# The merged edge loop of the second graph layer: qkv projections grouped in pairs, evacuated by VectorE

### What does this kernel compute?

```python
# N = 1250 nodes, 40000 edges (sorted by destination), 4 heads of 64
msg = xl[src] + xr[dst]
act = where(msg > 0, msg, 0.2 * msg)
e = einsum('ehd,hd->eh', act, att)
m = segment_max(e, dst)
p = exp(e - m[dst])
denom = segment_sum(p, dst)
out = segment_sum((p / denom[dst])[..., None] * xl[src], dst)
...
# the linear attention, D = 1024, reads the same normalized x
q, k, v = split(x @ W_qkv)
q = elu(q) + 1.0
k = elu(k) + 1.0
```

### Which lines change?

The projections of k and v are taken two tiles of 125 nodes at a time, so a chunk has 16 units in 20 steps: q in steps 0 to 2 and 4 to 6, k in 8 to 12, v in 14 to 18, none in 3, 7, 13 and 19. Both halves of a unit stand behind the score spread, and a k or v unit fills 512 columns of bank 2. VectorE now copies the bank out, once, in the step after the unit, between the one-hot and the scores; ScalarE works on that copy (negative part and Exp, in a buffer of its own); VectorE joins the parts with one maximum-and-add, one step later still. The stores take two tiles at a time. The two matmuls that open banks 0 and 1 ahead of the one-hot gather have 4 columns instead of 512. The moments at which weights are loaded and split move by a step.

```diff
--- before.py
+++ after.py
@@ -42,7 +42,6 @@
 UN = 5
 KR = 6
 GS = NQ // NC
-TWICE = [2, 1, 1, 2, 1, 2, 1, 2, 1, 1, 2, 1, 2, 1]
 FCH = [(0, 500), (500, 500), (1000, 250)]
 RCH = [(0, 418), (418, 416), (834, 416)]
 NEXP = 16
@@ -1978,26 +1977,26 @@
                     for v in (stage_r[0], stage_r[1], more_r)]
             pos = [0]
 
-            units_at = [[("q", j, s % 3)] for j in range(2) for s in range(3)]
-            tokens = iter([("k", 2, t) for t in range(NT)] + [("v", 3, t) for t in range(NT)])
-            units_at += [[next(tokens) for _ in range(n)] for n in TWICE]
-            units, first_of, elu_no = [], [], {}
-            for us in units_at:
-                first_of.append(len(units))
-                for x in us:
-                    if x[0] != "v":
-                        elu_no[len(units)] = len(elu_no)
-                    units.append(x)
+            units, unit_of = [], {}
+            for s in range(GS):
+                if s in (3, 7, 13, 19):
+                    continue
+                unit_of[s] = len(units)
+                if s < 7:
+                    units.append(("q", s // 4, s % 4))
+                else:
+                    units.append(("k", 2, 2 * (s - 8)) if s < 13 else ("v", 3, 2 * (s - 14)))
+            elu_no = {n: n for n, x in enumerate(units) if x[0] != "v"}
             NU, NL = len(units), len(elu_no)
             slot_ends = [max(i for i, x in enumerate(units) if x[1] == j) + 1 for j in range(4)]
-            SPLIT_AT = {18: 0, 2: 1, 5: 2, 11: 3}
+            SPLIT_AT = {18: 0, 2: 1, 6: 2, 12: 3}
 
             def unit_at(n):
 
                 what, j, t = units[n]
                 if what == "q":
                     return slice(0, 128), RCH[t][1]
-                return slice(0, P), CW
+                return slice(0, P), 2 * CW
 
             def w_slot(j, of, ks=slice(0, KR)):
                 return ring_k((s0 + j) % 2, KD, 128 if j < 2 else CW, of)[:, ks]
@@ -2014,7 +2013,9 @@
                 return of[0:parts, a:a + n]
 
             acc = inC(NW * PW).rearrange("p (w n) -> p w n", w=NW)
-            ub = [inC(2 * 418) for _ in range(2)]
+            ub = [inC(2 * CW) for _ in range(2)]
+            rest = UN * 4 * XW + 2 * KR * CW
+            ue = [bigB[:, rest + i * 2 * CW:rest + (i + 1) * 2 * CW] for i in range(2)]
             xg = bigB[0:P, 0:UN * 4 * XW]
             xg5 = xg.rearrange("p (k g h n) -> p k g h n", k=UN, g=4, h=GH)
             u = inC(4 * HID, P)
@@ -2086,12 +2087,15 @@
                         if n in elu_no:
                             sp.wait_ge(s_ud, c * NL + elu_no[n] + 1)
                         else:
-                            sp.wait_ge(s_ue, c * NU + n + 3)
+                            sp.wait_ge(s_ue, c * NU + n + 2)
+                        of = ub[n % 2][parts, 0:wd]
                         if what == "q":
                             to = QS[:, 2 * c + j, RCH[t][0]:RCH[t][0] + wd]
                         else:
-                            to = (KS if what == "k" else VS)[t * P:(t + 1) * P, c * CW:(c + 1) * CW]
-                        sp.dma_start(to, ub[n % 2][parts, 0:wd]).then_inc(s_us[n % 2], 16)
+                            to = (KS if what == "k" else VS)[t * P:(t + 2) * P, c * CW:(c + 1) * CW].rearrange(
+                                "(a p) n -> p a n", p=P)
+                            of = of.rearrange("p (a n) -> p a n", a=2)
+                        sp.dma_start(to, of).then_inc(s_us[n % 2], 16)
 
                     for i in range(2):
                         sp.sem_inc(s_us[i], 16)
@@ -2100,13 +2104,12 @@
                         if 1 <= q < NQ - 3:
                             sp.wait_ge(s_sp, q + 1)
                             dst_row(q + 3, (q + 3) % 4)
-                        load_slots(sp, s0 + 4 * c + 2 + sum(s >= x for x in (4, 7, 14)) - (s == 0 and c > 0))
-                        before = divmod(q - 1, GS)
-                        for n in range(NU) if q else ():
-                            if first_of[before[1]] <= n < first_of[before[1]] + len(units_at[before[1]]):
+                        load_slots(sp, s0 + 4 * c + 2 + sum(s >= x for x in (5, 9, 15)))
+                        for back in (1, 2):
+                            before = divmod(q - back, GS)
+                            n = unit_of.get(before[1]) if q >= back else None
+                            if n is not None and (n in elu_no) == (back == 2):
                                 store(before[0], n)
-                    for n in range(first_of[GS - 1], NU):
-                        store(NC - 1, n)
                     for i in range(2):
                         sp.wait_ge(s_us[i], 16 * (NC * NU // 2 + 1))
                     load_slots(sp, s0 + 4 * NC + 2)
@@ -2145,7 +2148,7 @@
 
                         tlo, cnt, base = b.tiles()
                         for i in range(2):
-                            nc.tensor.matmul(bank[i][0:P, :], zero16[:, 0:P], iota16[:, 0:512], start=True, stop=False,
+                            nc.tensor.matmul(bank[i][0:P, 0:4], zero16[:, 0:P], iota16[:, 0:4], start=True, stop=False,
                                              skip_group_check=True)
                         with pe.Fori(0, cnt) as r:
                             t = within(tlo + r, NT)
@@ -2169,23 +2172,31 @@
                                                  xg[:, ds(at * 4 * XW + g * XW, XW)], start=(g == 0), stop=(g == 3))
                         m.then_inc(s_ag, 1)
 
-                    def project(c, n):
+                    def project(c, n, half):
 
                         what, j, t = units[n]
-                        pe.wait_ge(s_ue, c * NU + n + 2)
-                        if n == 0 or units[n - 1][1] != j:
-                            pe.wait_ge(s_wl, c * 4 + j + 1)
+                        if half == 0:
+                            pe.wait_ge(s_ue, c * NU + n + 1)
+                            if n == 0 or units[n - 1][1] != j:
+                                pe.wait_ge(s_wl, c * 4 + j + 1)
+                        t += half if what != "q" else 0
                         at = slice(*((RCH[t][0], sum(RCH[t])) if what == "q" else (t * P, (t + 1) * P)))
                         w = [(w_hi(j)[:, k], w_slot(j, ring_r)[:, k]) for k in range(KR)]
                         x = [(x_hi[k // 2][:, k % 2, at], featA_r[:, k, at]) for k in range(KR)]
                         todo = [(w[k][a], x[k][b]) for k in range(KR) for a, b in ((0, 0), (0, 1), (1, 0))]
                         todo += [(w_slot(j, ring, k), featA[:, k, at]) for k in range(KR, KD)]
-                        parts, wd = unit_at(n)
-                        to = bank[2][parts, 0:wd]
-                        for i, (a, b) in enumerate(todo):
+                        now = range(len(todo))
+                        if what == "q":
+                            to = bank[2][:, 0:RCH[t][1]]
+                            now = now[0:9] if half == 0 else now[9:]
+                        else:
+                            to = bank[2][0:P, half * CW:half * CW + CW]
+                        for i in now:
+                            a, b = todo[i]
                             m = nc.tensor.matmul(to, *((a, b) if what == "q" else (b, a)), start=(i == 0),
-                                                 stop=(i == len(todo) - 1))
-                        m.then_inc(s_u, 1)
+                                                 stop=(i == len(todo) - 1), skip_group_check=True)
+                        if half:
+                            m.then_inc(s_u, 1)
 
                     def step(b, c, s, more=True):
 
@@ -2196,15 +2207,15 @@
                             hold(pe)
                             neighbours(b)
                             b.load(q + 1)
-                        if len(units_at[s]) > 1:
-                            project(c, first_of[s])
                         pe.wait_ge(s_sc, q + 1)
                         hold(pe)
                         for g in range(4):
                             m = nc.tensor.transpose(bank[3][:, g * P:(g + 1) * P], sc[:, g * 128:(g + 1) * 128],
                                                     ident[0:P, 0:P])
                         m.then_inc(s_sp, 1)
-                        project(c, first_of[s] + len(units_at[s]) - 1)
+                        if s in unit_of:
+                            project(c, unit_of[s], 0)
+                            project(c, unit_of[s], 1)
                         with pe.Fori(0, wcnt) as r:
                             i = wbase + r
                             aggregate(i)
@@ -2261,31 +2272,21 @@
                             act.wait_ge(s_u, (c + ahead) * NU - NU + slot_ends[j + 2] + 1)
                         nc.scalar.copy(w_hi(j), w_slot(j, ring)).then_inc(s_wh, 1)
 
-                    def evacuate(c, n):
-
-                        what, j, t = units[n]
+                    def exponent(c, n):
+
                         parts, wd = unit_at(n)
```

(57 more changed lines are left out.)

### Where does the old version spend its time?

One profiled execution on the slowest core, in us unless ns is written; L12 is line 12 of the kernel. 1 busy time (PEld: TensorE's weight loads), 2 busy tenths in 40 slices (PEclk: granted clock), 3 DMA queues, 4 the chain that ended last, 5 costly groups with the idle time before them and its releaser, 6 DMA issues. The chain is left out here.

```text
span 3989.8 us, 52649 instructions
## 1 busy us (share of the span) xinstructions
PE 3027.5 (76%) x16042; PEld 2461.4 (62%) x16043; DVE 1832.1 (46%) x2900; ACT 821.6 (21%) x1573; POOL 486.2 (12%) x470
## 2 busy tenths in 40 slices
PE   1789889879998959068993538888888887479676
PEld 0675548778887936055672427777777776339545
DVE  3039881134455343823223346666565665023433
ACT  0110101132222021011220123333343343011110
POOL 0000000000000000001112034444343331000000
PEclk9999999989998969557997669999999999589878
DMA  2100001111112201133854143333232322312001
GB/s 97 53 32 0 0 0 52 45 39 45 35 45 102 71 10 42 62 116 122 293 197 133 55 85 96 83 96 84 73 90 71 78 73 67 127 32 79 16 27 57
DMA packets 209743, 287.22 MB, mean 72 GB/s; under 512 B 43094, under 2 KB 169795, under 8 KB 208777
## 3 DMA queue, kind: packets, MB, share of 16 engines
q1 hardware_dynamic: 150182, 194.41, 15.6%
q0 software_dynamic: 54320, 71.87, 6.9%
q10 hardware_dynamic: 5040, 18.35, 1.1%
HBM read 218.33 MB, written 64.60 MB: 71 GB/s over the span
## 5 line engine op out<-in xcount | busy, mean ns | idle before, releaser
L2128 POOL DMA_INDIRECT bigB<-XL,edge_ix x320 | 407.1, 1272 | 146.2 <-issue 73.1
L565 PE MATMUL banks<-ident,stage 125*128 125x125 f32 x400 | 88.5, 398 | 377.1 <-DVEq L527 372.1
L565 PEld LDWEIGHTS banks<-ident,stage 125*128 125x128 f32 x400 | 71.7, 210 | 394.2 <-issue 378.6
L575 PE MATMUL banks<-stage_r,featA_r 128*125 128x256 f32 x960 | 272.1, 283 | 21.6 <-DVE bigB_r L1282 13.1
L1675 POOL DMA_INDIRECT featA<-XN,tok_i x35 | 33.0, 943 | 2046.4 <-POOLq L1458 1804.3
L2168 PE MATMUL banks<-bigB,bigC 125*128 x960 | 240.5, 393 | 49.1 <-ACT bigC L2253 29.5
L575 PE MATMUL banks<-stage_r,bigB_r 128*125 128x256 f32 x960 | 272.2, 284 | 0.0
L729 PE MATMUL banks<-stage 125*125 125x500 f16 (+1 forms) x1176 | 235.8, 351 | 14.1 <-DVE stage L688 9.0
L575 PE MATMUL banks<-ring_r,featA_r 128*125 128x256 f32 (+1 forms) x800 | 246.6, 308 | 0.0
L2168 PEld LDWEIGHTS banks<-bigB,bigC 125*128 125x128 f32 x960 | 178.9, 190 | 93.5 <-issue 64.3
L729 PEld LDWEIGHTS banks<-stage 125*125 125x125 f16 x1176 | 148.0, 139 | 102.5 <-DVE stage L688 47.6
(11 more groups left out here) (396 smaller groups left out, 6493.7 us busy)
## 6 DMA issues: line engine op xcount, KB each, us to landing
bigC<-in_L_ffn_W SPq DMA_DIRECT2D x32, 1024.0 KB, 10.7
YS<-featA ACTq DMA_DIRECT2D x35, 512.0 KB, 4.6
XN<-stage SPq DMA_DIRECT2D x20, 500.0 KB
bigC<-DR SPq DMA_DIRECT2D x80, 125.0 KB, 3.3
ring<-in_L_mix_W_qkv SPq DMA_DIRECT2D x8, 1024.0 KB, 8.2
bigB<-XL,edge_ix POOLq DMA_INDIRECT x320, 4.0
bigC<-in_x SPq DMA_DIRECT2D x10, 500.0 KB
stage<-in_x SPq DMA_DIRECT2D x4, 1250.0 KB
```

The costliest lines, as they stand in the source:

```text
L565: m = nc.tensor.transpose(bank[2 * i + k // 4][:, (k % 4) * P:(k % 4 + 1) * P], y[:, i, k * 128:(k + 1) * 128], ident[0:P, 0:P])
L575: m = nc.tensor.matmul(out_, a, b, start=(i == 0), stop=(i == len(todo) - 1))
L2128: nc.gpsimd.indirect_dma_start(out=xg[:, (k * 4 + g) * XW:(k * 4 + g + 1) * XW], out_offset=None, in_=XL, in_offset=bass.IndirectOffsetOnA ...
```

### What were the times without the change?

| | |
|---|---|
| median of the timed runs | 3980.82 us |
| the profiled execution's own time | 3991.59 us |
| its span in the trace | 3989.8 us |
| mean granted TensorE clock | 0.879 of full speed |
| TensorE busy (matmul) | 3027.5 us, 76% of the span |
| VectorE busy | 1832.1 us, 46% |
| ScalarE busy | 821.6 us, 21% |
| GpSimd busy | 486.2 us, 12% |

### What was predicted before the run?

The prediction took TensorE and the hardly shorter chain of VectorE and ScalarE to share the stage's limit. Its terms, -60 -15 +42 +8 +10, were summed as about -15 to -20 us, giving 3963 us, range 3935 to 3995.

### What happened to the run time?

Slower: a run takes 2.1% more time than it did.

The changed kernel took 4082.89 us (median of 5 runs, 4049.0 to 4099.05), the kernel before 3982.41 us beside it: a ratio of 1.0211, 95% interval 1.0168 to 1.0254. It is about 2.1% slower, outside the range of the prediction. The profiled execution of the changed kernel was the shortest of the five (4049.0 us, span 4047.3 us, granted clock 0.867 where the kernel before had 0.879), so its difference of span, 57.5 us, is smaller than that of the medians.

A forecast was written before the change was run, and what follows sets the result against it.

The forecast's parts named there:

- two behind the spread in 10 steps of 20 ... I charge 10 us for that: TensorE after the score spread: aggregate and window transposes some 2.9 us later there, work less even; 10 us slower.
- ScalarE's evacuation in two-unit steps is gone: 60 us: Six two-unit steps per chunk: VectorE's wait for ScalarE's mask, about 100 us over the stage, goes; perhaps 60 us saved.
- VectorE's copies cost 42 us: VectorE ahead of the scores: copying 512 columns costs 0.65 us in 64 steps, 42 us, most on its chain.
- Some 0.2 us for the wider sum, 8 us: VectorE's chain: the wider sum adds some 0.2 us, mostly on the chain, 8 us slower.
- The opening matmuls give 15 us: TensorE's two opening matmuls a step: about 0.4 us a step saved, useful only where TensorE limits, 15 us of 32.
- Uneven work, four steps with none: Four steps have no projection unit, and VectorE sets the pace there; charged within the 10 us for the later aggregate.
- The counter-case: VectorE limits nearly every step: copy costs full 42 us, uneven TensorE work another 20, only 40 of waits go: 4005 us.
- The five terms: Over the stage: evacuation waits -60, opening matmuls -15, VectorE's copy +42, wider sum +8, later aggregate and uneven work +10 us.

### Why was the prediction wrong?

**The outcome and its cause.** The changed kernel took 4082.89 us against 3982.41 (ratio 1.0211, 1.0168 to 1.0254). The prediction was 3963 us, with 3935 to 3995 as its range: wrong in sign and outside the range. The loss sits in the stage, the edge loop from its first to its last score spread (the transposes by which TensorE takes over VectorE's scores): 987.6 us before, 1057.7 after. The main cause is that both halves of a projection stand behind the score spread. With one half put ahead of the spread and all else as changed, the stage took 957 us, 100 us less. Two halves hold TensorE for some 6 us (twice about 3.1), and VectorE, which takes its work in order, stands still at what needs TensorE next: in steps with two windows at the add for the second window, which needs the step's first aggregate. That wait was 103.5 us, against 24.4 before, and it stands ahead of the next scores, for which TensorE then waits (119.8 us, 76.5 before). The other part is VectorE's new copy of the projection, ahead of the scores as well. With the first aggregate put ahead of the projection and the copy behind the scores, all else as changed, VectorE's waits for the aggregate and the projection were 10.5 and 8.6 us, the stage took 994 us and the kernel 1.0010 (0.9980 to 1.0040) of the time before. Of these 64 us of the stage 31 came with the copy moved, and 33 when the aggregate was moved too.

**The step that failed: "two behind the spread in 10 steps of 20 ... I charge 10 us for that".** The term was 10 us; splitting the halves around the spread was worth 100 us of the stage. The prediction saw that the aggregate (the sum of the gathered rows) comes 2.9 us later, and put only 10 us on that and on the uneven load together. It did not follow who waits for the aggregate. In a two-window step VectorE's add for the second window does, and the next one-hot and the scores stand behind the add. Two-window steps went from 14.47 to 16.19 us, 65 us in 38 steps, one-window steps only from 10.67 to 10.79 us. The timeline of one such step before showed it: aggregate 3.5 us after the spread, the add of the second window 3.0 us after the aggregate's start and free of any wait for it. In the changed kernel, where this add does wait, it starts 2.6 us after the aggregate's start. So there was about half a microsecond of slack, for a delay of 3 to 4.5 us.

**"ScalarE's evacuation in two-unit steps is gone: 60 us".** The wait it removes is real: VectorE's idle time before the masked maximum, until ScalarE's mask, fell from 106.3 to 52.4 us, 54 us. It did not show in the time, since the same engine waited longer elsewhere in the step. With one half put ahead of the spread and all else as changed, the kernel took 0.9958 (0.9919 to 0.9997) of the time before and the stage 957 us instead of 987, so the regrouped work can be 30 us quicker in the stage. With both halves behind the spread, but the aggregate ahead of them and the copy behind the scores, this wait was down by the same 54 us and the stage took 994 us, no less than before. Whether ScalarE's evacuation gave anything by itself was not measured; the 60 us are not shown in any run.

**"VectorE's copies cost 42 us".** Right in size: 64 copies were 41.9 us of work, and with the copy cut to 8 columns (10.7 us) the stage was 33 us shorter. Moving it behind the scores gave 31 us as well, so in the changed kernel its length was what it cost. What was missed is that the copy is also a wait for the projection, placed in front of the scores: 31.0 us as it stands, and 108.2 us when the aggregate alone was moved ahead of the projection, a run that took 4095.12 us and won nothing. One wait had turned into the other.

**"Some 0.2 us for the wider sum, 8 us".** This term had the wrong sign. The sums are longer (629 ns against 481) but fewer (44 against 64), 27.7 us of work against 29.8.

**"The opening matmuls give 15 us".** Cut to 4 columns in the kernel before, with nothing else changed, they gave a ratio of 0.9956 (0.9924 to 0.9987), about 18 us, which is compatible, though the profile finds only 2 us of it in the stage (985 us against 987).

**"Uneven work, four steps with none".** The load itself costs little: with the aggregate ahead of the projection and the copy behind the scores, the same uneven load took 994 us in the stage, before 987 us.

**The counter-case.** It put VectorE's copy at its full 42 us, uneven TensorE work at 20 and the saved waits at 40, for 4005 us. The copy's part came about as it says; the wait for the late aggregate, and so the size, it did not have.

**The sum.** The five terms add up to -15 us, not -15 to -20; that is small beside the miss.

### What carries over to other kernels?

When work on one engine is moved behind a hand-over, list every instruction of the other engines that needs something produced after it, and read its slack in the trace (here half a microsecond before the add of the second window); an in-order engine passes the delay on to all that stands behind that instruction. Look at the steps by kind: the mean step and the busy shares hid that 65 of 70 us sat in the steps with two windows. And when a repair takes one wait away and nothing comes back, look for the next wait in the same queue before dropping the theory: moving the aggregate alone gave nothing, moving the copy alone 31 us of the stage, both together 64 us.

### What did the runs show of the hardware?

TensorE's granted clock is not even within a step. In one two-window step of the changed kernel it was 1.00 (2.4 GHz) from 3040 to 3044 us of the span, 0.53 in the next 3.4 us, nearly all at the lower level (1.2 GHz), and 0.97 to 3051 us; the projection's 256-column matmuls were 0.28 us long, then 0.41 us, then 0.28 us. From 3030 to 3044 us, before it fell, TensorE had been busy for 8.92 of 14 us.

Over the stage the mean granted clock was 0.960 before and 0.922 after, so a lower clock can be part of the 70 us. It is not the whole cause. With the aggregate ahead of the projection and the copy behind the scores it was 0.934, still well below before, and the stage was within 7 us of before. With the copy cut to 8 columns and the aggregate left late it was 0.935 and the stage took 1024 us, 30 us more than with both moves at the same clock. How much of the rest a lower clock adds, and whether the waits bring it about, no run here separates.
